# One transformer block, its expert layer and two closing norms: shorter VectorE steps, gate logits as extra columns, joint register loads, another order of the first loads

## The chip, the cores and the metric

One core of one Trainium2 chip runs the whole program in one launch. The engines are TensorE (PE, with its weight loads PEld), VectorE (DVE), ScalarE (ACT), GpSimd (POOL) and SyncE (SP), which issues most DMAs. The metric is the device time of one launch in microseconds (us). Three runs of the kernel before took 548.27, 551.81 and 552.53 us, the median is 551.81.

## The reference

Input are 16 sequences of 256 tokens with 128 features. Two sublayers follow each other, each closed by a norm over the features:

```python
x = layernorm(x + attn1(x))        # 16 heads of 8, 4 key/value heads, rms norm and rope on q and k,
                                   # scores = tanh(qk / sqrt(8) / 50) * 50, causal softmax, @ w_o
x = layernorm(x + ffn(x))
# ffn(x), over all 4096 tokens in 16 batches of 256 rows of the kernel:
hn = layernorm(x) * ln1_g + ln1_b
q, k, v = hn @ wq + bq, hn @ wk + bk, hn @ wv + bv       # 16 heads of 8, blocks without a mask
x = x + softmax(q k^T / sqrt(8)) v @ wo + bo
hn2 = layernorm(x) * ln2_g + ln2_b
e = argmax(hn2 @ gate_w + gate_b)                        # one of 8 experts for each token
return x + (relu(hn2 @ w1[e] + b1[e]) @ w2[e] + b2[e])
```

## The kernel before

The work is cut into 16 batches of 256 tokens and, for the experts, 39 slots of 128 rows. Each batch n passes six stages, whose steps carry a letter: a (transpose, q/k/v projection, rope, rms norm), b (scores, tanh, exp and mask of the first attention), c (its values, output projection, residual and norm statistics), d (second projection, maxima of the scores), e (exponentials of the second attention) and f (its values, output projection, residual, gate logits, argmax, rank of each token in its expert, scatter of the rows to DRAM). Steps g belong to a slot s: load of 128 rows that share an expert and of that expert's first weight, transpose, two products with a ReLU between, residual, norm, scatter to the output. Four plans (`p_plan`, after batches 7, 11, 14 and 15) turn the counts so far into a table of slots, `slots`; the first three give slots 0 to 8, 9 to 16 and 17 to 22, the last gives slots 23 to 38.

The order is written out: the table `ORDER` gives every step of every batch or slot a number, `pipeline` walks the steps in that order for each engine, and each engine runs its own steps strictly one after the other. Between engines, and between two dependent instructions of one engine, semaphores are waited for. `w_fill` steps are products of a constant tile that nobody reads.

PSUM has two rings of two buffers, `ring_s` for scores and `ring_p` for the rest, and two single tiles: `out1` for stage c and `out2` for stage f. All of stage f of a batch goes through `out2`: values (`f_pv`), transposes (`f_ob`, `f_oT`), projection (`f_y`), transpose of the result (`f_hT`), gate logits (`f_gate`) and ranks (`f_rank`). So `f_pv` of batch n+1 waits until VectorE has added the ranks of batch n (`rb1` of `f_place`).

From `f_y` to the ranks the chain is: DVE `f_r` (residual, L1413); then on one side `f_mo` (statistics, L1315, L1319) and POOL `f_pow` (L1668 to L1671), on the other PE `f_hT` (L982), ACT `f_hTc` (L1163), PE `f_gate` (L990); both meet in DVE `f_pick`, one step of seven instructions (`lg` L1430, `top` L1434, `rev` L1437, `top2` L1441, `hot` L1443), each waiting for the one ahead. Then PE `f_rank` (L998) and DVE `f_place` (`rb` L1450, `place` L1455, `pos` L1460). Likewise `a_split` (L1270 to L1277), `normalise` in `c_o` and `f_o` (L1302, L1305) and `moments` (L1315, L1319) are steps of several dependent instructions.

At the start SP issues the identity, the tokens of batch 0 and six pieces of the first weight, then the biases, then the tokens of batches 1 to 3; ACT issues the tables and the other weights. PE and DVE begin with a wait for all of the first weight:

```python
            pe.wait_ge(qkv1_in, 16 * len(QKV1))
```

In a slot, POOL computes the reciprocal root (`g_rs`, L1705), DVE the normed row (`g_y`, L1554), and POOL scatters it (`g_out`, L1710). The numbers of row and expert are read from `slots` into registers, one at a time for slots below 23 and four at a time (`load_slots`, L614) from there on.

## Time and profile before

| | |
|---|---|
| median of three runs | 551.81 us (548.27 to 552.53) |
| the profiled execution | 550.07 us |
| its span, from the first instruction to the last | 548.3 us |
| busy in the span: PE, DVE, ACT, POOL | 488.7, 433.9, 404.6, 346.7 us |
| instructions | 15131 |
| moved by DMA | 36.44 MB, 66 GB/s on average |

A row of the trace gives the start in us from the span's start, the busy time in us, the engine, the line of the kernel, the operation, and output<-input; `xN` merges N instructions that stood in one run. In square brackets stands how long the engine had been idle before it and what it had waited for last. PEld is the weight load of TensorE, SPq and ACTq are the sequencers that issue DMAs. Rows of groups give total busy time and mean nanoseconds of one, and behind the bar the idle time ahead of the group with its causes. PEclk is the granted TensorE clock as a part of full speed.

### The profile page before, as it was taken

What the parts mean: (1) busy time and instruction counts of PE and PEld (TensorE: products, weight loads), DVE (VectorE), ACT (ScalarE), POOL (GpSimd) and SP (SyncE); (2) the same over time, 40 slices, a digit from 0 to 9 for tenths busy, and PEclk for the clock granted to TensorE, in tenths of its full rate; (3) what the DMA queues carried; (4) which work ended last, traced back from release to release, by engine and by line L of the source; (5) the groups of instructions that cost most, each with busy time, mean ns of one, the idle gap of its engine ahead of it and who ended that gap; (6) DMA issues with size and microseconds to landing.
All of it is one profiled execution on the core that took longest, in us unless ns stands there. A gap on an engine that the chain in (4) does not pass through costs nothing. (4 is left out here: it accounts for less than half of the span.)

```text
span 548.3 us, 15131 instructions
## 1 busy us (share of the span) xinstructions
PE 488.7 (89%) x5301; PEld 302.8 (55%) x5301; DVE 433.9 (79%) x1153; ACT 404.6 (74%) x566; POOL 346.7 (63%) x665
## 2 busy tenths in 40 slices
PE   3589899999999999999999999999999989979981
PEld 2345454545555554554546556575555747669871
DVE  1638889889999899898989889999998968573542
ACT  1299769899999997888897989886877536425650
POOL 4257744568668757657747686686667264584664
PEclk9789899999999999999999999999999989998996
DMA  5802000000000000100022140001062094556530
GB/s 135 251 13 81 11 2 1 13 7 19 20 12 24 22 13 22 32 11 21 32 67 62 43 133 12 7 27 47 31 166 62 11 318 154 140 170 191 171 93 13
DMA packets 32915, 36.44 MB, mean 66 GB/s; under 512 B 8338, under 2 KB 24888, under 8 KB 32712
## 3 DMA queue, kind: packets, MB, share of 16 engines
q1 hardware_dynamic: 28796, 27.71, 17.7%
q0 software_dynamic: 2784, 6.43, 3.4%
q10 hardware_dynamic: 1260, 1.32, 0.8%
q8 instruction: 44, 0.72, 0.6%
q14 instruction: 31, 0.25, 0.2%
HBM read 22.51 MB, written 13.23 MB: 65 GB/s over the span
## 5 line engine op out<-in xcount | busy, mean ns | idle before, releaser
L1394 DVE TENSOR_REDUCE mx<-ring_s 128x4 f32<-128x1024 f32 x128 | 153.0, 1218 | 14.0 <-PE ring_s L922 12.5
L1150 ACT ACTIVATE p<-ring_s 128x1024 f32<-128x1024 f32 x128 | 126.3, 1029 | 20.7 <-PE ring_s L940 20.2
L1096 ACT ACTIVATE p<-ring_s 128x1024 f32<-128x1024 f32 x96 | 97.4, 1029 | 13.5 <-PE ring_s L826 12.7
L1629 POOL TENSOR_SCALAR_AFFINE_SELECT p<-p 128x512 f32<-128x512 f32 (+1 forms) x96 | 74.6, 793 | 48.4 <-ACT p L1102 48.1
L1102 ACT ACTIVATE p<-p 128x2048 f32<-128x2048 f32 x64 | 94.6, 1491 | 1.7 <-issue 1.2
L954 PE MATMUL out<-p,v 128*32 128x256 f32 x1024 | 67.2, 388 | 0.2 <-DVE rb L1450 0.2
L1710 POOL DMA_INDIRECT out<-t_y,t_row x39 | 40.1, 1028 | 19.6 <-DVE t_y L1554 12.5
L922 PE MATMUL ring_s<-kc,qs 32*128 32x256 f16 x512 | 48.5, 277 | 3.8 <-DVE mx L1394 1.0
L1633 POOL TENSOR_SCALAR stack<-stack 128x256 f16<-128x256 f16 (+2 forms) x80 | 29.3, 386 | 33.3 <-DVE stack L1277 18.7
L778 PE MATMUL ring_p<-blank 128*128 128x256 f16 x184 | 40.5, 303 | 10.0 <-DMA w_qkv<-in_L_attn_w_v 9.2
L940 PE MATMUL ring_s<-qs,kc 32*128 32x256 f16 x512 | 45.2, 273 | 2.6 <-DMA qs<-mT 1.2
L1058 PE MATMUL ring_p<-w_down,t_midT 128*128 x312 | 44.1, 285 | 0.0
L839 PE MATMUL out<-p,v 128*32 128x256 f32 x512 | 41.3, 394 | 1.3 <-POOL p L1629 0.7
L954 PEld LDWEIGHTS out<-p,v 128*32 128x32 f32 x1024 | 28.2, 110 | 24.3 <-issue 10.8
L1699 POOL DMA_INDIRECT routed_rows<-row,pos x32 | 33.7, 1054 | 9.8 <-issue 7.5
L826 PE MATMUL ring_s<-qs,kT 32*128 32x512 f16 x192 | 36.5, 384 | 3.6 <-ACT p L1096 1.5
L1058 PEld LDWEIGHTS ring_p<-w_down,t_midT 128*128 128x128 f32 x312 | 38.0, 192 | 1.0
L1705 POOL TENSOR_TENSOR t_rs<-t_ve,small 128x1 f32<-128x1 f32 x39 | 22.3, 575 | 24.0 <-DVE t_ve L1547 23.6
L922 PEld LDWEIGHTS ring_s<-kc,qs 32*128 32x128 f16 x512 | 14.8, 92 | 31.2 <-issue 12.2
L778 PEld LDWEIGHTS ring_p<-blank 128*128 128x128 f16 x184 | 17.4, 108 | 25.8 <-issue 11.1
L1172 ACT ACTIVATE t_hT<-ring_p,ln_cols 128x128 f32<-128x128 f32 x39 | 17.9, 463 | 16.3 <-PE ring_p L1031 15.8
L940 PEld LDWEIGHTS ring_s<-qs,kc 32*128 32x128 f16 x512 | 16.2, 93 | 23.3 <-issue 6.2
(211 smaller groups left out, 1047.5 us busy)
## 6 DMA issues: line engine op xcount, KB each, us to landing
w_up<-in_L_ffn_w SPq DMA_DIRECT2D x39, 256.0 KB, 3.0
routed_rows<-padrow SPq DMA_DIRECT2D x8, 660.0 KB, 5.4
t_row<-routed_rows SPq DMA_DIRECT2D x39, 132.0 KB, 2.4
xs<-in_L_attn_x SPq DMA_DIRECT2D x16, 128.0 KB, 2.2
pick_bits<-in_c_pick SPq DMA_DIRECT2D x1, 1024.0 KB, 5.4
routed_rows<-padrow SPq DMA_DIRECT2D x7, 132.0 KB, 2.1
out<-t_y,t_row POOLq DMA_INDIRECT x39
routed_rows<-row,pos POOLq DMA_INDIRECT x32, 2.6
```

Source lines behind the costliest of these rows:

```text
L778: nc.tensor.matmul(spare[:, 0:256], blank[:, 0:P], blank[:, 0:256], start=True, stop=True)
L839: nc.tensor.matmul(out1[32 * c:32 * c + 32, half * S:(half + 1) * S], v1[:, n % 2, 0, i, v, :], p1[:, 3 * half + g, j * 512 + v * S:j * 51 ...
L922: mm = nc.tensor.matmul(bank(f"d_mx{j}", n)[:, z * 512 + g * S:z * 512 + (g + 1) * S], qs2[32 * i:32 * i + 32, n % 2, 2 * k + g, t * P:(t ...
L940: mm = nc.tensor.matmul(bank(f"e_sc{u}", n)[:, j * 512 + v * S:j * 512 + (v + 1) * S], kc2[32 * i:32 * i + 32, n % 2, g, keys * P:(keys + ...
L954: mm = nc.tensor.matmul(out2[32 * c:32 * c + 32, half * S:(half + 1) * S], v2[:, n % 2, keys, 8 * half + 2 * c + v, :], p2[:, u, at:at + S ...
L1058: mm = nc.tensor.matmul(bank("g_down", s)[:, 0:D], t_midT[:, s % 2, c * P:(c + 1) * P], w_down[:, bass.ds(e * FF + c * P, D)], start=False ...
L1096: nc.scalar.activation(p1[:, u], bank(f"b_sc{u}", n)[:], ACT.Tanh, scale=float(ISQ / CAP)).then_inc(b_s.sem, 1)
L1102: nc.scalar.activation(at, at, ACT.Exp, scale=CAP).then_inc(b_x.sem, 1)
L1150: nc.scalar.activation(p2[:, u], bank(f"e_sc{u}", n)[:], ACT.Exp, scale=float(ISQ)).then_inc(e_s.sem, 1)
L1394: nc.vector.tensor_reduce(mx2[:, t, 2 * pair:2 * pair + 2, 2 * k:2 * k + 2], bank(f"d_mx{j}", n)[:].rearrange("p (z g s) -> p z g s", z=2, ...
L1629: nc.gpsimd.affine_select(out=w, in_=w, compare_op=ALU.is_ge, fill=0.0, base=0, pattern=[[0, w.shape[1]], [1, P]], channel_multiplier=-1). ...
L1710: pool.indirect_dma_start(out=out_d, out_offset=bass.IndirectOffsetOnAxis(ap=t_row[:, s % 8, 2 * D:2 * D + 1].bitcast(I32), axis=0), in_=t ...
```

## The change

Five things change, and `ORDER` is another table throughout.

1. Steps of several dependent instructions become steps of one: `a_split` becomes `a_qn`, `a_hi`, `a_lo`; `c_o` and `f_o` give up their reciprocals to `c_rec` and `f_rec`; statistics become `c_st`, `c_mo`, `f_st`, `f_mo`; `f_pick` becomes `f_lg`, `f_top`, `f_rev`, `f_top2`, `f_hot`; `f_place` becomes `f_rb0`, `f_rb1`, `f_place`, `f_pos`. The order can put other work between them.
2. The transpose of the result, its copy and the gate product (`f_hT`, `f_hTc`, `f_gate`) go. The logits of the residual come as 8 more columns of the second projection (384 to 392 columns), scaled by one new VectorE instruction for each half batch into 8 more columns of `x1`; those of the attention's output come as 8 more columns of its projection (128 to 136), whose weight `w_out2 @ w_gate` is made once by `p_fold4` and `p_fold5`. The residual sum then has 136 columns, of which 8 are the logits before the norm's scale.
3. Registers are loaded four at a time for all slots.
4. First loads: PE waits for the identity and the tokens alone before its first transpose, the first weight is split over both issuing queues, the tokens of batches 1 and 2 go ahead of the other weights, and those go to SP. Constants are waited for later (`p_init`, `c_pow`).
5. The reciprocal root of the first two batches on VectorE has 9 instructions where it had 11.

The rings of PSUM and `out1`, `out2` are as before. The diff without the order's numbers, cut:

```diff
@@ lists of steps
-ON_TENSOR = set("... f_y f_hT f_gate f_rank ...")
+ON_TENSOR = set("... f_y f_rank ... p_fold4 p_fold5 ...")
@@ tiles
+DE = D + E
-        w_qkv2 = sb("w_qkv2", [P, 3 * D])
-        w_out2 = sb("w_out2", [P, D])
+        w_qkv2 = sb("w_qkv2", [P, 3 * D + E])
+        w_out2 = sb("w_out2", [P, DE])
-        w_gate = sb("w_gate", [P, E])
+        w_gate = w_qkv2[:, 3 * D:]
-        x1 = sb("x1", [P, 4, T, D])
+        x1 = sb("x1", [P, 4, T, DE])
-        r2 = sb("r2", [P, 2, T, D])
+        r2 = sb("r2", [P, 2, T, DE])
...
@@ registers
         def load_slots(engine, which, s, top):
-            s -= (s - JOINED) % FOUR
+            _, lo, hi = PLANS[plan_of(s)]
+            first = s - (s - lo) % FOUR
+            last = min(first + FOUR, hi)
...
@@ SyncE
-            for j, (dst, src) in enumerate(QKV1):
+            sp.dma_start(*EYE).then_inc(eye_in, 16)
+            load_x(0)
+            for dst, src in QKV1[0:2]:
                 sp.dma_start(dst, src).then_inc(qkv1_in, 16)
-                if j == 0:
-                    load_x(0)
-            for dst, src in BIASES:
+            load_x(1)
+            load_x(2)
+            sp.dma_start(*CONSTS[0]).then_inc(consts_in, 16)
+            for dst, src in WEIGHTS + BIASES:
                 sp.dma_start(dst, src).then_inc(weights_in, 16)
+            sp.dma_start(*CONSTS[1]).then_inc(consts_in, 16)
+            load_x(3)
@@ TensorE
-            pe.wait_ge(qkv1_in, 16 * len(QKV1))
...
             def a_xT(n):
+                if n == 0:
+                    pe.wait_ge(eye_in, 16)
...
             def a_qkv(n):
+                if n == 0:
+                    pe.wait_ge(qkv1_in, 16 * len(QKV1))
...
-                nc.tensor.matmul(bank(f"d_qkv{t}", n)[:, 0:3 * D], hnT[:, t * P:(t + 1) * P], w_qkv2[:],
+                nc.tensor.matmul(bank(f"d_qkv{t}", n)[:, 0:3 * D + E], hnT[:, t * P:(t + 1) * P], w_qkv2[:],
                                  start=True, stop=True).then_inc(d_t.sem, 1)
...
-                    mm = nc.tensor.matmul(out2[:, t * D:(t + 1) * D], oT2[:, t * P:(t + 1) * P], w_out2[:],
+                    mm = nc.tensor.matmul(out2[:, t * DE:(t + 1) * DE], oT2[:, t * P:(t + 1) * P], w_out2[:],
                                           start=False, stop=(t == T - 1))
                 mm.then_inc(f_t.sem, 1)
-            def f_hT(n):
-                pe.wait_ge(f_v.sem, f_v.upto(n, "x2"))
-                for t in range(T):
-                    mm = nc.tensor.transpose(out2[:, t * P:(t + 1) * P], r2[:, n % 2, t, :], eye)
-                mm.then_inc(f_t.sem, 1)
-
-            def f_gate(n):
-                pe.wait_ge(f_s.sem, f_s.upto(n, "hT"))
...
+            def p_fold4(n):
+                pe.wait_ge(fold_v.sem, fold_v.upto(0, "sum"))
+                claim("p_fold4", n)
+                nc.tensor.transpose(bank("p_fold4", n)[:, 0:D], w_out2[:, 0:D], eye)
+                nc.tensor.transpose(bank("p_fold4", n)[:, D:2 * D], b_out2[:, 0:D], eye).then_inc(fold_t.sem, 1)
+
+            def p_fold5(n):
+                pe.wait_ge(gain_s.sem, gain_s.upto(0, "turned"))
+                claim("p_fold5", n)
+                nc.tensor.matmul(bank("p_fold5", n)[:, 0:E], t_y[:, 0, :], w_gate, start=True, stop=True)
...
@@ ScalarE
-            for dst, src in CONSTS:
-                act.dma_start(dst, src).then_inc(consts_in, 16)
-            for dst, src in WEIGHTS:
-                act.dma_start(dst, src).then_inc(weights_in, 16)
+            for dst, src in QKV1[4:] + QKV1[2:4]:
+                act.dma_start(dst, src).then_inc(qkv1_in, 16)
+            act.dma_start(*ROPE).then_inc(rope_in, 16)
...
-            def f_hTc(n):
-                act.wait_ge(f_t.sem, f_t.upto(n, "hT"))
-                nc.scalar.copy(h2T[:], out2[:, 0:S]).then_inc(f_s.sem, 1)
@@ VectorE
+                nc.vector.tensor_scalar(x1[:, n % 4, t, D:], bank(f"d_qkv{t}", n)[:, 3 * D:3 * D + E], rl1[:, n % 2, 0, t:t + 1],
+                                        None, ALU.mult)
...
-                nc.vector.tensor_tensor(r2[:, n % 2], out2[:, 0:T * D].rearrange("p (t d) -> p t d", t=T), x1[:, n % 4],
+                nc.vector.tensor_tensor(r2[:, n % 2], out2[:, 0:T * DE].rearrange("p (t d) -> p t d", t=T), x1[:, n % 4],
                                         ALU.add).then_inc(f_v.sem, 1)
...
-            def f_pick(n):
-                dve.wait_ge(f_t.sem, f_t.upto(n, "gate"))
+            def f_lg(n):
+                dve.wait_ge(f_v.sem, f_v.upto(n, "x2"))
                 dve.wait_ge(f_p.sem, f_p.upto(n, "rstd"))
...
-                    last = nc.vector.scalar_tensor_tensor(lg[:, t, :], out2[:, t * E:(t + 1) * E], rl3[:, t:t + 1],
+                    last = nc.vector.scalar_tensor_tensor(lg[:, t, :], r2[:, n % 2, t, D:], rl3[:, t:t + 1],
                                                           b_gate[:, t, :], ALU.mult, ALU.add)
                 last.then_inc(f_v.sem, 1)
+
+            def f_top(n):
                 dve.wait_ge(f_v.sem, f_v.upto(n, "lg"))
                 nc.vector.tensor_reduce(top[:], lg[:], X, ALU.max).then_inc(f_v.sem, 1)
+
+            def f_rev(n):
                 dve.wait_ge(f_v.sem, f_v.upto(n, "top"))
...
```

What `ORDER` makes of it at three places. The first is PE at the start of the program (`blank` marks the fillers; `xs` are the tokens, `w_qkv,xT` the first projection, `identh,stack` the transposes of q and k, `qs,kT` the first scores). Before:

```order
L778 MATMUL ring_p<-blank 128x256
L784 MATMUL ring_p<-ident,xs 128x128 x2
L778 MATMUL ring_p<-blank 128x256 x6
L791 MATMUL ring_p<-w_qkv,xT 128x192 x2
L778 MATMUL ring_p<-blank 128x256 x5
L784 MATMUL ring_p<-ident,xs 128x128 x2
L778 MATMUL ring_p<-blank 128x256 x11
L791 MATMUL ring_p<-w_qkv,xT 128x192 x2
L778 MATMUL ring_p<-blank 128x256 x4
L784 MATMUL ring_p<-ident,xs 128x128 x2
L778 MATMUL ring_p<-blank 128x256
L802 MATMUL ring_p<-identh,stack 128x128 x8
```

and now:

```order
L796 MATMUL ring_p<-blank 128x256 x10
L804 MATMUL ring_p<-ident,xs 128x128 x2
L813 MATMUL ring_p<-w_qkv,xT 128x192 x2
L796 MATMUL ring_p<-blank 128x256 x2
L804 MATMUL ring_p<-ident,xs 128x128 x2
L796 MATMUL ring_p<-blank 128x256
L813 MATMUL ring_p<-w_qkv,xT 128x192 x2
L796 MATMUL ring_p<-blank 128x256 x6
L824 MATMUL ring_p<-identh,stack 128x128 x8
L796 MATMUL ring_p<-blank 128x256 x3
L832 MATMUL ring_p<-identh,stack 128x128 x2
L848 MATMUL ring_s<-qs,kT 128x512 x2
```

Fillers that stood behind the first transposes stand ahead of them, and the transpose of batch 2's tokens no longer stands ahead of batch 0's q and k.

The second is DVE in stage f of batch 2, from the logits to the one-hot row. Before, one block:

```order
L1430 SCALAR_TENSOR_TENSOR lg<-out,rl,b_gate 128x8 x2
L1434 TENSOR_REDUCE top<-lg 128x2
L1437 SCALAR_TENSOR_TENSOR rev<-lg,top,small 128x8 x2
L1441 TENSOR_REDUCE top<-rev 128x2
L1443 TENSOR_TENSOR hot<-rev,top 128x16
L1227 COPY v<-ring_p 128x8x2x8
L1230 TENSOR_TENSOR rot<-ring_p,rope 128x320
```

Now (`lg` and three instructions of batch 7's rope stand just ahead; `qs` and `kc` are copies for batch 4, `rec` and `o` belong to the first attention of batch 5, `mx` to the maxima of batch 4):

```order
L1256 TENSOR_TENSOR sw<-ring_p,rope 128x40x4
L1494 TENSOR_REDUCE top<-lg 128x2
L1327 COPY qs<-ring_p 128x1024
L1336 RECIPROCAL rec<-out 128x32
L1499 SCALAR_TENSOR_TENSOR rev<-lg,top,small 128x8 x2
L1342 TENSOR_TENSOR o<-out,rec 128x256
L1332 COPY kc<-ring_p 128x1024
L1505 TENSOR_REDUCE top<-rev 128x2
L1509 TENSOR_TENSOR hot<-rev,top 128x16
L1446 TENSOR_REDUCE mx<-ring_s 128x2x2
L1516 TENSOR_TENSOR rb<-out,rb 128x16
```

Between the links of the chain stand instructions of three other batches.

The third is POOL behind the last scatter of rows to DRAM, where only slots are left (`t_rs` is `g_rs`, `out_0` the output). Before:

```order
L1699 DMA routed_rows<-row,pos 34688x264 x2
L1710 DMA out_0<-t_y,t_row 4096x128
L1705 TENSOR_TENSOR t_rs<-t_ve,small 128x1 x2
L1710 DMA out_0<-t_y,t_row 4096x128 x2
L1705 TENSOR_TENSOR t_rs<-t_ve,small 128x1 x2
L1710 DMA out_0<-t_y,t_row 4096x128
L1705 TENSOR_TENSOR t_rs<-t_ve,small 128x1
L1710 DMA out_0<-t_y,t_row 4096x128 x2
L1705 TENSOR_TENSOR t_rs<-t_ve,small 128x1
L1710 DMA out_0<-t_y,t_row 4096x128
```

and now:

```order
L1772 DMA routed_rows<-row,pos 34688x264 x2
L1778 TENSOR_TENSOR t_rs<-t_ve,small 128x1 x2
L1783 DMA out_0<-t_y,t_row 4096x128
L1778 TENSOR_TENSOR t_rs<-t_ve,small 128x1
L1783 DMA out_0<-t_y,t_row 4096x128
```

The last two rows then alternate. Before, a root stands directly ahead of its own slot's scatter for slots 23, 24, 25, 28, 31 and 32; now it does so for none, since the root of the next slot stands between the two.

## Rows read from the trace of the kernel before

**Rows 1.** The page's first line.

```profile
span 548.3 us, 15131 instructions
```

**Rows 2.** Windows: stretch, length, busy PE, PEld, DVE, ACT, POOL (xcount), PEclk, DMA, GB/s.

```profile
0.00:26.00 26.00, 10.95 (x53) 8.16 (x53) 9.17 (x39) 3.95 (x9) 9.59 (x23) 0.87 0.70 182
107.00:483.00 376.00, 355.74 (x4104) 211.07 (x4104) 333.49 (x850) 303.88 (x390) 253.00 (x492) 1.00 0.19 57
483.00:549.00 66.00, 46.96 (x368) 43.15 (x366) 28.15 (x119) 27.66 (x86) 37.93 (x47) 0.90 0.42 122
```

**Rows 3.** Timeline of stage f: ranks of batch 4, values of batch 5, ranks of batch 15.

```profile
203.10 0.37 DVE L1450 TENSOR_TENSOR rb<-out,rb 128x16 f32<-128x16 f32 x2
204.52 1.07 PE L954 MATMUL out<-p,v 128*32 128x256 f32 x16
482.04 0.37 DVE L1450 TENSOR_TENSOR rb<-out,rb 128x16 f32<-128x16 f32 x2
```

**Rows 4.** Timeline of the start, first 27 us, PE and POOL.

```profile
9.21 0.40 PE L778 MATMUL ring_p<-blank 128*128 128x256 f16 x1 [9.21 <-DMA w_qkv<-in_L_attn_w_v]
11.11 1.49 PE L791 MATMUL ring_p<-w_qkv,xT 128*128 128x192 f32 x4
18.22 0.69 PE L784 MATMUL ring_p<-ident,xs 128*128 128x128 f32 x2 [4.60 <-DMA xs<-in_L_attn_x]
19.25 1.19 POOL L1633 TENSOR_SCALAR stack<-stack 128x256 f16<-128x256 f16 x4 [3.43 <-DVE stack L1277]
24.37 0.61 PE L802 MATMUL ring_p<-identh,stack 128*128 128x128 f16 x8
26.05 0.39 PE L826 MATMUL ring_s<-qs,kT 32*128 32x512 f16 x2 [0.85 <-DVE kT L1288]
```

**Rows 5.** DMA issues of the first weight: KB each, median us to landing; and their issuing.

```profile
w_qkv<-in_L_attn_w_q SPq DMA_DIRECT2D x4, 16.0 KB, 5.1
1.72 2.71 SPq L694 DMA_DIRECT2D w_qkv<-in_L_attn_w_q  x4
4.47 1.80 SPq L694 DMA_DIRECT2D w_qkv<-in_L_attn_w_k  x1
```

**Rows 6.** Groups of instructions by line over the whole span.

```profile
L982 PE MATMUL out<-ident,r 128*128 128x128 f32 x32 | 6.6, 287 | 0.4 <-DVE r L1413 0.3
L990 PE MATMUL out<-w_gate,h2T 128*128 128x8 f32 x64 | 9.4, 255 | 0.3 <-issue 0.3
L893 PE MATMUL ring_p<-w_qkv,hnT 128*128 128x384 f32 x64 | 26.4, 510 | 0.5 <-issue 0.5
L1163 ACT COPY h2T<-out 128x256 f32<-128x256 f32 x16 | 5.9, 366 | 5.0 <-PE out L982 4.9
L1375 DVE TENSOR_SCALAR v<-ring_p,rl 128x128 f32<-128x128 f32 x32 | 11.0, 342 | 0.0
```

**Rows 7.** Timeline of DVE in batch 4, the end of its argmax chain.

```profile
200.88 0.17 DVE L1441 TENSOR_REDUCE top<-rev 128x2 f32<-128x16 f32 x1
201.09 0.17 DVE L1443 TENSOR_TENSOR hot<-rev,top 128x16 f16<-128x16 f32 x1
201.18 0.35 DVE L1302 RECIPROCAL rec<-out 128x32 f32<-128x32 f32 x1
```

**Rows 8.** POOL's groups from 494 us on, and its timeline there.

```profile
L1710 POOL DMA_INDIRECT out<-t_y,t_row x19 | 19.3, 1018 | 12.6 <-DVE t_y L1554 9.5 <-issue 3.1
L1705 POOL TENSOR_TENSOR t_rs<-t_ve,small 128x1 f32<-128x1 f32 x18 | 10.3, 576 | 6.5 <-DVE t_ve L1547 6.3
500.37 0.61 POOL L1705 TENSOR_TENSOR t_rs<-t_ve,small 128x1 f32<-128x1 f32 x1 [4.65 <-DVE t_ve L1547]
511.08 1.03 POOL L1710 DMA_INDIRECT out<-t_y,t_row  x1 [1.19 <-DVE t_y L1554]
533.76 1.03 POOL L1710 DMA_INDIRECT out<-t_y,t_row  x1 [0.37 <-issue]
```

**Rows 9.** Waits: total us, times, longest us.

```profile
DVE rec L1302 <- PE out L852: 5.2, 3, 4.2
```

More of the change, by code:

```diff
@@ new lines @@
+    "p_bT": (186,),
+    "p_bTc": (208,),
+    "p_bias": (144,),
+    "p_bias2": (171,),
+    "p_fold0": (50,),
+    "p_fold1": (104,),
+    "p_fold2": (113,),
+    "p_fold3": (130,),
+    "p_fold4": (158,),
+    "p_fold5": (166,),
+    "p_folds0": (69,),
+    "p_folds1": (110,),
+    "p_gain": (34,),
+    "p_init": (415,),
+    "p_parts": (399,),
+    "p_plan": (1445, 2082, 2461, 2542),
+    "p_rows": (1186,),
+    "p_scale": (90,),
+    "p_turn": (119,),
+    "p_turned": (164,),
+    "q_pad0": (2340,),
@@ L534, in post_ln_block @@
         c_p = steps("c_p", "more minus rstd x1")
[L535 to L537 removed]
+        gain_s = steps("gain_s", "gain b1 b2 w1 w2 bv turned")
+        fold_t = steps("fold_t", "x0 x1 x2 x3 x4 x5")
+        fold_v = steps("fold_v", "b1 b2 w1 w2 sum wg bg top rest middle less bo")
         MAXES = " ".join(f"max{j}" for j in range(8))
@@ L551, in post_ln_block @@
         e_s = steps("e_s", " ".join(f"exp{j}" for j in range(8)))
-        f_t = steps("f_t", "pv0 pv1 pv2 pv3 ob oT y hT gate rank")
-        f_s = steps("f_s", "sum oT hT")
+        f_t = steps("f_t", "pv0 pv1 pv2 pv3 ob oT y rank")
+        f_s = steps("f_s", "sum oT")
         f_v = steps("f_v", "rec o x2 st mv lg top rev top2 hot rb0 rb1 place pos")
@@ L682, in a_load @@
                 wait(sp, c_v, n - 4, "res")
-                if n > 0:
+                if n > 3:
                     load_x(n)
```

471 lines of the change are left out of this document (244 added, 227 removed), and 141 rows, old and new, of the table ORDER.

## The prediction

> **What bounds the kernel now.** I read the windows first, then the timeline of stage f, the start and the end. The profiled execution took 550.07 us, of which 548.3 us are the span [rows 1] and 1.8 us lie around it; the median of the runs is 551.81 us, 1.7 us more. In the stretch from 107 to 483 us, where batches follow each other, PE is busy 355.74 of 376 us (95%), DVE 333.49 (89%), ACT 303.88 (81%) at full PE clock [rows 2]. No engine is free enough to be ignored, and none is quite full. What ties the batches together is the tile `out2`: the ranks of batch 4 are added at 203.10 us, and the first values of batch 5, which need the tile, start at 204.52, 1.05 us after the addition ended [rows 3]. From the ranks of batch 4 to those of batch 15 it takes 482.04 - 203.10 = 278.9 us, 25.4 us for each of 11 batches [rows 3]. So a batch costs about one pass through `out2`, filled with the work of its neighbours. Before that lies a start in which PE is busy 10.95 of 26 us at a mean clock of 0.87 [rows 2], so partly at the lower of the two levels, and behind it an end of 66 us with slots only, PE busy 46.96 us [rows 2].
>
> **The start.** PE begins at 9.21 us, when the last piece of the first weight has landed, and starts the projection of batch 0 at 11.11, with a transpose and fillers between [rows 4]. Now these stand ahead of the wait. The weight's six pieces are split: ACT issues w_k, w_v and two of the four w_q. By the issues' own times [rows 5] w_k takes 1.80 us and a w_q 2.71 / 4 = 0.68; with w_v priced as a w_q, the last issue begins some 0.8 + 1.8 + 2 x 0.68 = 4.0 us into the span and lands 5.1 us later, at 9.1. The projection so starts near 9.1 and not at 11.11: 2.0 us. The bound for the landing is no better than the old wait (a gain of 1.7) and, if two queues halve it, 6.5 us (4.6).
> The stack of batch 0 is ready at 19.25 + 1.19 = 20.44 us, but its transposes start at 24.37, because PE first waited for the tokens of batch 1 until 18.22 and then ran the steps behind them [rows 4]. Now those tokens are issued fifth on SP and not behind all biases, and the transpose of batch 2 no longer stands ahead: 3.9 us. The root has two instructions less on DVE, 0.2 us each by the spacing of the chain in rows 7: 0.4 us. Against it, the rope now stands behind the root, so POOL's sum of the rope is exposed: I take 1.0 us, a little under POOL's four copies of the stack with 1.19 [rows 4]. Sum: 2.0 + 3.9 + 0.4 - 1.0 = 5.3 us earlier first scores than 26.05 [rows 4]. I take **5.3**, with bounds 2 and 8. The other weights now queue on SP behind the first; they are needed only after the first scores, and if they are late, that is a rival below.
>
> **The middle, PE.** Gone are 32 transposes with 6.6 us and the gate products with 9.4 us of busy time [rows 6]. New are 8 columns on 384 of the second projection, 26.4 x 8 / 384 = 0.55 us [rows 6], the same again for the wider output projection, and `p_fold4`, `p_fold5` once, four small products of about 0.29 us [rows 6]. Net some -14 us, nearly all between 100 and 483 us: 3.5% of PE's work there.
> **ACT** loses 16 copies, 5.9 us, and with them 5.0 us of waits for PE [rows 6]; 1.5% to 2%.
> **DVE, links.** The spacing of the argmax chain shows what a dependent instruction costs: `top2` starts at 200.88 and `hot`, which needs it, at 201.09, 0.21 us later and 0.04 us after its end; `rec`, which needs neither, starts 0.09 us after `hot`, while that still runs [rows 7]. A dependent successor thus costs 0.12 us more than an independent one. Counted in the two orders without root, plans and slots, there are 288 such links; 236 stand back to back before, 135 now. 101 x 0.12 = 12.1 us less.
> The Trainium skill (VectorE: DVE Perf Modes, "The DRAIN you can't avoid") says that the next instruction does not start until the pipeline of the last is empty, and its rules for authors advise few instructions rather than few semaphores. By that rule the links would save nothing, and this sum would be 0 where the row gives 12.1 us; the row's `rec` starts before `hot` ends, so I go by the row.
> **DVE, new instructions.** 32 scalings of 8 logits columns. The trace has none; below, the spacing of an independent 16-element instruction, 0.09 us [rows 7], above, the 128-column scaling from the same PSUM tile, 0.34 us [rows 6]. Nearest in size and source is the rank addition, 0.37 us for two [rows 3], so 0.18: +5.9 us, bounds 2.9 and 10.9. Net -6 us, 1.8% of 333.
> **Sum of the middle.** The chain from residual to logits loses transpose, copy and product, but still goes through POOL's root, so its latency falls little by itself; I let it fall with the engines' work. PE 3.5%, DVE 1.8%, ACT 2%: 2% of 376 us is **7.5 us**. Bounds: 0, if the pass through `out2` keeps its length; 15, if each of 15 passes loses 1 us.
> Joint register loads I cost at nothing: the reads move from SP and PE, one every fourth slot and four times as long, and the tokens' and weights' loads are issued several slots ahead, which hides them; if that cover went, the first slot of a plan would wait for four reads instead of one.
>
> **The end.** Six slots stand alone on POOL: root, then the row on DVE, then the scatter after an idle 1.19 us, so 0.58 + 1.19 + 1.03 + 0.04 = 2.84 us. Where the next root is ahead, the scatter waits 0.37 us, 2.02 us in all [rows 8]. In the new order none stands alone: 6 x 0.82 = **4.9 us**. POOL's idle there is 12.6 + 6.5 us, of which 4.65 is one wait for the first rows of the last plan and stays [rows 8]. Bounds: 0, if the loads of rows become the wait that is late next; 9, if POOL only alternates. PE would need 47 us for what it does in that stretch [rows 2], so it is no bound before that.
>
> **Sum.** 550.07 - 5.3 - 7.5 - 4.9 = 532.4 us. **Forecast 532.**
>
> **Rivals.** *Links save nothing (0.13).* If a dependent and an independent successor cost DVE the same, it has 5.9 us more work. Then its passes grow by 1.8% of 376, 6.7 us, where I took 7.5 off: 550.1 - 5.3 + 6.7 - 4.9 = 546.6. Against it: the spacing in [rows 7]. For it stands the rule of the Trainium skill named above.
> *The split chain becomes hostage (0.09), the slower side.* Place: DVE, from `lg` to `rb1`, in batches 1 to 3, 5, 6 and 8 to 11. Before, nothing stood inside the argmax block; now `rec` and copies of other batches do, and they can wait for PE. Such a wait of `rec` took 5.2 / 3 = 1.7 us [rows 9]. It lies on the pass through `out2`, so it delays the next batch in full. With one such wait and 0.7 us of foreign work in each of 9 passes that is 22 us: 550.1 - 5.3 - 4.9 + 22 = 562. From 1.2 us in each of 15 passes (18 us) on, the whole gain is gone. Against it: that wait occurred only three times in the whole trace.
> *The pass is shorter than the work says (0.15).* The transpose-copy-product path was often the later of the two that met in the logits; without it each of 15 passes loses 1 us more than I count: 532 - 15 = 517.
> *The loads eat the start (0.11).* Weights behind tokens on SP delay the first projections of stage d, and only 1 us of the start is left: 536.7.
> The forecast keeps 0.52.
>
> **Numbers.** A run of this kernel can't tell a change of less than 1%, about 5.5 us, from none. Forecast, shorter pass and late loads are faster by more than that (0.52 x 0.97 + 0.15 + 0.11 x 0.9), and half of the links' case is: 0.81. Within 1%: 0.10. Slower: 0.09. Range 517 to 547: it takes in the shorter pass and the links' case, and leaves out the hostage chain.
>
> **What would show it.** First scores near 20.7 us, and not 26. The first `rec` or `kc` after `hot` start before its end, and DVE busy near 428 us, not 434; PE near 475. The distance between rank additions near 24.8 us on average from batch 4 to 15. Behind the last plan, scatters every 2.0 us with idle of 0.4 ahead. Wrong I would be if DVE showed long idle ahead of `rev`, `rec` or `rb` inside the chain, if DVE's busy time rose, or if POOL at the end waited for rows from DRAM instead of for DVE.

## The result, and the profile after

The changed kernel takes 542.83 us (median of 20 runs, 539.12 to 550.95), the kernel before, run beside it, 548.37 us. The ratio is 0.9893, 95% interval 0.9865 to 0.9922: about 1.1% faster, where 3.6% was forecast. Times here are medians over all executions; ratios leave out slow ones, more than 1.5% above the fastest of their kernel, four of the changed kernel's 20. The profiled execution took 539.99 us, 538.3 of them span.

The page of the changed kernel, answering [rows 1], and its clock in 40 slices:

```profile
span 538.3 us, 14817 instructions
PE 482.6 (90%) x5228; PEld 290.7 (54%) x5228; DVE 432.5 (80%) x1183; ACT 401.4 (75%) x551; POOL 348.0 (65%) x665
PEclk7589799999999899999999999999999997999996
```

PE lost 6.1 us of busy time and not 14, DVE 1.4 and not 6. The windows that answer [rows 2], of the start, of an equally long middle and of the end (busy us of PE, its weight loads, DVE, ACT, POOL; then PE's clock, DMA share, GB/s):

```profile
0.00:26.00 26.00, 15.87 (x64) 8.44 (x64) 12.81 (x46) 8.67 (x13) 9.90 (x24) 0.65 0.65 170
102.00:478.00 376.00, 351.77 (x4059) 202.80 (x4055) 332.14 (x871) 300.20 (x374) 251.90 (x490) 0.99 0.19 58
478.00:538.30 60.30, 44.91 (x368) 41.56 (x368) 28.98 (x124) 28.22 (x87) 38.54 (x48) 0.93 0.44 130
```

In the middle DVE is busy 332.14 us for 333.49 before, PE 351.77 for 355.74, ACT 300.20 for 303.88 [rows 2]. The rank additions of batches 0, 4 and 15, from DVE's timeline:

```profile
101.58 0.37 DVE L1516 TENSOR_TENSOR rb<-out,rb 128x16 f32<-128x16 f32 x2
204.80 0.17 DVE L1516 TENSOR_TENSOR rb<-out,rb 128x16 f32<-128x16 f32 x1
477.56 0.17 DVE L1516 TENSOR_TENSOR rb<-out,rb 128x16 f32<-128x16 f32 x1
```

Before, the first stood at 106.48 us, the last at 482.04 [rows 3]. So the start gave 4.9 us; the middle, from first to last, takes 376.0 us where it took 375.6; and what follows takes 60.7 us where it took 66.3, 5.6 less. **Start and end gave about what was forecast, the middle gave nothing.** These parts explain the 10.1 us between the two profiled executions (550.07 and 539.99 us); the medians are only 5.5 us apart, since the first profile lies 1.7 us above its median and the second 2.8 below. A second profile of the changed kernel (541.09 us) has its first rank addition at 100.54 us, 375.8 us of middle and 63.0 behind it.

From batch 4 to 15 it is 272.8 us, 24.8 per batch, the very number forecast, and from batch 0 to 4 6.6 us longer than before. That is the mark and not the speed: when the ranks of batch 4 are added, 51 of DVE's 128 maxima are done in the new order, and 48 were in the old one. At batches 0 and 15 the two orders have done the same number, 16 and 128, so the whole middle can be compared.

### The profile page after: what moved, and what is told of

Its sections match the earlier page's. It is cut to its first block, busy times and chain, and to the rows that moved or that the text cites. A ratio compares the mean times of both kernels' runs of the same rounds, so it can differ in the third digit from the quotient of the medians.

```text
span 538.3 us, 14817 instructions
## 1 busy us (share of the span) xinstructions
PE 482.6 (90%) x5228; PEld 290.7 (54%) x5228; DVE 432.5 (80%) x1183; ACT 401.4 (75%) x551; POOL 348.0 (65%) x665
## 4 chain that ended last, share of the span: by engine, by line
PE 36%; DVE 23%; issue 8%; POOL 5%; DMA 4%; ACT 2%; SPq 1%; POOLq 0%; ACTq 0%; DVEq 0%
DVE mx L1446 7%; PE out L976 6%; PE ring_s L944 4%; PE ring_s L962 3%; PE ring_p L1078 3%; DMA t_row<-routed_rows 3%; PE out L861 2%; PE ring_p L1066 2%; PE ring_p L796 2%; PE ring_p L915 2%; PE ring_s L848 2%; DMA out<-t_y,t_row 1%; PE ring_p L922 1%; PE out L874 1%; DVE lg L1488 1%
## 5 line engine op out<-in xcount | busy, mean ns | idle before, releaser
L1446 DVE TENSOR_REDUCE mx<-ring_s 128x4 f32<-128x1024 f32 x128 | 153.8, 1219 | 14.1 <-PE ring_s L944 12.9
L1173 ACT ACTIVATE p<-ring_s 128x1024 f32<-128x1024 f32 x128 | 126.4, 1029 | 18.0 <-PE ring_s L962 17.1
L1700 POOL TENSOR_SCALAR_AFFINE_SELECT p<-p 128x512 f32<-128x512 f32 (+1 forms) x96 | 75.1, 796 | 51.7 <-ACT p L1121 51.1
L796 PE MATMUL ring_p<-blank 128*128 128x256 f16 x181 | 43.8, 304 | 6.2 <-DVE sw L1257 3.1
L962 PE MATMUL ring_s<-qs,kc 32*128 32x256 f16 x512 | 46.7, 272 | 1.9 <-DMA qs<-mT 0.6
L976 PEld LDWEIGHTS out<-p,v 128*32 128x32 f32 x1024 | 28.0, 110 | 23.8 <-issue 10.5
L848 PE MATMUL ring_s<-qs,kT 32*128 32x512 f16 x192 | 38.4, 402 | 1.6 <-DVE kT L1322 0.5
L796 PEld LDWEIGHTS ring_p<-blank 128*128 128x128 f16 x181 | 16.5, 104 | 28.2 <-issue 16.2
```

The lines of the kernel that those rows point to most:

```text
L796: nc.tensor.matmul(spare[:, 0:256], blank[:, 0:P], blank[:, 0:256], start=True, stop=True)
L848: mm = nc.tensor.matmul(bank(f"b_sc{u}", n)[:, j * 512:(j + 1) * 512], kT1[32 * i:32 * i + 32, n % 2, keys * P:(keys + 1) * P], rows, star ...
L962: mm = nc.tensor.matmul(bank(f"e_sc{u}", n)[:, j * 512 + v * S:j * 512 + (v + 1) * S], kc2[32 * i:32 * i + 32, n % 2, g, keys * P:(keys + ...
L976: mm = nc.tensor.matmul(out2[32 * c:32 * c + 32, half * S:(half + 1) * S], v2[:, n % 2, keys, 8 * half + 2 * c + v, :], p2[:, u, at:at + S ...
L1173: nc.scalar.activation(p2[:, u], bank(f"e_sc{u}", n)[:], ACT.Exp, scale=float(ISQ)).then_inc(e_s.sem, 1)
L1446: nc.vector.tensor_reduce(mx2[:, t, 2 * pair:2 * pair + 2, 2 * k:2 * k + 2], bank(f"d_mx{j}", n)[:].rearrange("p (z g s) -> p z g s", z=2, ...
```

## Experiments

Times are medians; ratios are to the kernel before, run on the same chip. "Middle" is from the first to the last rank addition in each profile, with DVE's busy and idle time in it and the time for which PE's granted clock stood at the lower level, 0.50. Line numbers of the experiments are shifted by a few lines.

| kernel | us | ratio, 95% interval | middle | DVE busy | DVE idle | at 0.50 |
|---|---|---|---|---|---|---|
| before | 548.4 | 1 | 375.6 | 333.1 | 42.5 | 3.4 |
| changed | 542.8 | 0.9893 (0.9865–0.9922) | 376.0 | 332.1 | 43.9 | 10.2 |
| changed, again | 540.7 | 0.9866 (0.9833–0.9899) | 375.8 | 331.5 | 44.2 | 10.2 |
| no_mid_fill | 542.5 | 0.9909 (0.9872–0.9945) | 375.5 | 331.9 | 43.6 | 23.9 |
| pick_joined | 570.4 | 1.0422 (1.0325–1.0519) | 406.4 | 337.1 | 69.3 | 53.3 |
| pick_dve | 553.9 | 1.0072 (1.0016–1.0127) | 385.8 | 334.7 | 51.1 | 28.7 |
| links_undone | 573.9 | 1.0474 (1.0386–1.0561) | 407.0 | 342.1 | 64.9 | 44.4 |
| cols_none | 539.3 | 0.9850 (0.9774–0.9927) | 374.1 | 329.3 | 44.8 | 6.8 |
| cols_on_act | 556.1 | 1.0183 (1.0102–1.0263) | 387.7 | 328.5 | 59.2 | 17.1 |
| cols_old_order | 555.9 | 1.0130 (1.0075–1.0184) | 383.4 | 339.2 | 44.3 | 20.5 |
| old_order_no_cols | 558.7 | 1.0174 (1.0122–1.0225) | 387.9 | 336.4 | 51.5 | 27.3 |
| old_order_work_back | 559.5 | 1.0201 (1.0151–1.0251) | 384.8 | 338.8 | 46.0 | 13.7 |
| gain_work_back | 554.2 | 1.0111 (1.0078–1.0145) | 391.8 | 332.7 | 59.0 | 20.5 |
| tail_alone | 549.1 | 0.9990 (0.9941–1.0038) | 377.8 | 332.4 | 45.4 | 17.1 |

**Is PE's work the limit of the middle?** The first theory was that the middle follows PE's work; its rivals, that DVE's queue sets it.

```diff
+KEPT = tuple(_r for _r in ORDER["w_fill"] if not 415 < _r < 2500)
+ORDER["w_fill"] = KEPT
```

> The changed kernel without its filler products on PE from the end of the first batch to the last ones (some 130 of 229 fillers and some 30 us of PE's busy time go; nothing reads what they write). Theory C (PE's work sets the length of the middle, as the prediction assumed when it let the middle fall with the work): PE loses 8% of its work there, and the kernel takes 505 to 530 us. Theory A or B (DVE's queue and the chain through out2 set it, and PE's freed time is only filled): 540 to 548 if the granted clock stays at 0.99, and 560 or more if PE falls to the lower clock.

No change in the time. PE's busy time in the middle fell to 339.37 us:

```profile
100.29:475.83 375.54, 339.37 (x3910) 195.71 (x3923) 331.92 (x871) 299.24 (x374) 252.72 (x491) 0.97 0.19 58
```

Two effects cancel in it. From the ranks of batch 4 to those of batch 7 PE's clock stood at 0.50 for 17.1 us, in the changed kernel never; first without the fillers, then the changed kernel (its clock is the third number from the end):

```profile
200.06:272.24 72.18, 65.55 (x712) 32.05 (x712) 61.11 (x149) 57.39 (x69) 51.45 (x102) 0.88 0.08 23
204.80:271.27 66.47, 63.54 (x752) 33.10 (x752) 59.65 (x149) 57.56 (x69) 51.29 (x102) 1.00 0.08 25
```

These three passes take 5.7 us longer, the other twelve together 6.2 us less. So the unchanged total does not show that such work is free: without it the passes get shorter where the clock holds, and longer where it falls.

**Does the split chain cost or pay?** In the changed kernel the first maximum (`top`) and the pick (`hot`) of batch 3 lie 3.3 us apart, with copies and a reciprocal of other batches between; before, they lay 0.9 apart:

```profile
173.08 0.17 DVE L1494 TENSOR_REDUCE top<-lg 128x2 f32<-128x16 f32 x1
173.29 1.08 DVE L1499 SCALAR_TENSOR_TENSOR rev<-lg,top,small 128x8 f32<-128x8 f32 x2
174.40 0.17 DVE L1505 TENSOR_REDUCE top<-rev 128x2 f32<-128x16 f32 x1
174.49 0.68 DVE L1332 COPY kc<-ring_p 128x1024 f16<-128x1024 f16 x1
175.09 0.68 DVE L1327 COPY qs<-ring_p 128x1024 f16<-128x1024 f16 x1
175.68 0.35 DVE L1336 RECIPROCAL rec<-out 128x32 f32<-128x32 f32 x1
176.07 0.42 DVE L1342 TENSOR_TENSOR o<-out,rec 128x256 f32<-128x256 f32 x1
176.41 0.17 DVE L1509 TENSOR_TENSOR hot<-rev,top 128x16 f16<-128x16 f32 x1
176.69 1.23 DVE L1446 TENSOR_REDUCE mx<-ring_s 128x4 f32<-128x1024 f32 x1
```

First the pick was joined and the ranks moved forward with it, then the pick alone, then nearly all chains:

```diff
 # pick_joined
+f_top, f_rev, f_top2, f_hot: ranks f_lg + 0.1 ... f_lg + 0.4
+f_rank, f_rb0, f_rb1: ranks at most f_lg + 5.5, + 8.5, + 8.6
 # pick_dve: the first line alone
 # links_undone
+_join("f_lg", "f_top", "f_rev", "f_top2", "f_hot")
+_join("a_qn", "a_hi", "a_lo", after="a_kT")
+_join("c_rec", "c_o"); _join("f_rec", "f_o")
+_join("c_r", "c_st", "c_mo"); _join("f_r", "f_st")
+_join("f_st", "f_mo", after="f_ln"); _join("f_rb0", "f_rb1", "f_place")
```

> The changed kernel, but the four short steps behind the logits (top, rev, top2, hot) stand together on DVE again, right behind the logits, and the ranks on PE and the rank additions on DVE follow at the distance that they had in the kernel before. Theory A (the chain split over DVE's queue lengthens the pass through out2: from the first maximum to the pick it now takes 2.5 us instead of 0.85 in ten of 16 batches): that time falls back to about 0.85 us, the time from the first to the last rank addition falls from 376.0 us by 6 to 12, and the kernel takes 531 to 537 us. Theory B (DVE's own time is the limit, and independent neighbours save it): about 40 links are back to back again, 40 x 0.12 = 4.8 us more for DVE, 545 to 548 us. Theory C (the pass is limited by PE's work, wherever the pick stands): no change, 541 to 545.

> The changed kernel, but top, rev, top2 and hot stand together right behind the logits on DVE; the ranks on PE and the rank additions keep their places. (With the ranks moved forward as well, PE waited 34 us for the pick.) Theory A (foreign work inside the split chain lengthens the pass through out2): the pick is ready earlier, PE never waits for it, and the kernel takes 538 to 541 us. Theory D (where the ranks stand in PE's queue sets the pass, so that the split chain costs nothing, and what it saves on DVE is real): 4 x 10 links back to back cost DVE 4.8 us, and the kernel takes 544 to 549 us. Rival (DVE has the room): 541 to 545.

> The changed kernel, but nearly all short chains on DVE stand together again: rotated head and its two parts, reciprocal and product, residual, statistics and moments, the pick, the two rank additions and the place. Theory B (a dependent neighbour costs DVE 0.12 us more, and DVE's own time sets the middle): about 100 links x 0.12 = 12 us more, 551 to 556 us. Theory D (the links save what the trace shows, overlap 7.6 us and small gaps 2.1 us, but waits between the engines take the gain up): 543 to 550. Theory A (the split chains only delay others): 530 to 541.

All three are slower than the changed kernel, by their ratios some 29, 10 and 32 us, so theory A, that joining the pick shortens the pass, falls. pick_joined changed two things at once: with the ranks early, PE's weight loads waited 18.6 us for the pick.

```profile
PEld out L1013 <- DVE hot L1517: 18.6, 14, 3.0
```

pick_dve and links_undone are the cleaner ones, though in them too the joined steps move forward in DVE's queue. The latter has 249 back-to-back links where the changed kernel has 135, and DVE's busy time in its middle is 10.0 us more, 0.09 per link. But its idle time grew by 21 us too, most of it ahead of the maxima:

```profile
103.10:510.08 406.98, 365.68 (x4046) 207.06 (x4059) 342.12 (x872) 301.10 (x374) 252.74 (x487) 0.95 0.17 53
DVE mx L1465 <- PE ring_s L963: 28.0, 40, 2.6
```

**What do the new columns cost?** The 32 scalings were left out (the logits then lack that part, and tokens go to other experts), then moved to ACT.

```diff
-nc.vector.tensor_scalar(x1[:, n % 4, t, D:], bank(f"d_qkv{t}", n)[:, 3 * D:3 * D + E], rl1[:, n % 2, 0, t:t + 1],
-                        None, ALU.mult)
 # cols_on_act adds, one step and a half behind d_b:
+act.wait_ge(d_v.sem, d_v.upto(n, f"qkv{t}"))
+nc.scalar.activation(x1[:, n % 4, t, D:], ..., ACT.Identity, scale=rl1[:, n % 2, 0, t:t + 1])
```

> The changed kernel without the 32 new scalings of 8 columns on DVE; the columns stay zero, so the logits lack that part and the routing is another one. It bounds what that work costs. Theory B (DVE's own time is the limit): 32 x 0.134 = 4.3 us less, 537 to 540 us. Theory D (waits in the order of the queues fill what is saved): 541 to 545.

> The changed kernel, but the 32 new scalings of 8 logits columns run on ACT, behind DVE's reading of the same bank, and not on DVE. DVE gets back their time, 4.3 us by spacing in the trace; ACT gets 32 x about 0.2 = 6.4 us more. Theory B (DVE's own time is the limit): 536 to 540 us. Theory A (the chain and its waits are the limit, not the work): no change, 541 to 545. Rival (ACT's wait for DVE, in line ahead of exponentials, becomes the new wait, and it holds PE's ring bank longer): 546 to 560.

Left out, DVE is busy 2.8 us less and the middle 1.9 us shorter; the total, 539.3 us, is not told apart from the changed kernel's. Nor is the middle: single_loads below, which has the scalings, took the same 374.1 us, both with 6.8 us at 0.50. On ACT they cost 13 us: DVE is relieved by 3.6 us, but ACT now waits in line ahead of the exponentials:

```profile
ACT x L1169 <- DVE v L1440: 10.9, 13, 2.1
```

**Work or order?** The next run gives the changed work the order of before: every table entry of before, with the chains' links side by side, and the logits' three steps dropped.

```diff
-ORDER = { ... of the changed kernel }
+ORDER = { ... of the kernel before }
+f_pick -> f_lg, f_top, f_rev, f_top2, f_hot   (rank + 0.1 each; a_split, c_o, f_o, c_mo, f_mo, f_place likewise)
+del ORDER["f_hT"], ORDER["f_hTc"], ORDER["f_gate"]
```

> All instructions of the changed kernel (logits as columns, joint register loads, new first loads), but in the order of the kernel before: every chain of DVE stands together, slots' roots at the end too. It separates the order from the work. The prediction's step (PE 14 us, ACT 6 us and DVE -6 us less work, and the middle falls with the mean of the engines): without the split, DVE has 4.3 us more and PE and ACT less, so the middle falls by 3 to 5 us from 375.6, and the kernel takes 538 to 544 us. Theory D (only DVE's queue and the waits in it count; what PE and ACT save is worth nothing): the middle takes 376 to 384 us, the end 66 as before, the start falls by 3 to 5, and the kernel takes 546 to 556.

The window of its middle:

```profile
106.34:489.77 383.43, 352.97 (x4003) 202.53 (x4016) 339.16 (x872) 300.28 (x375) 251.84 (x491) 0.97 0.18 57
```

So in that order the new work makes the middle 7.9 us **longer** and DVE 6.1 us busier, though PE and ACT have less to do; the new order takes 7.1 us of DVE and 7.5 us of the middle off again. The two parts of the change cancel there. The first scores come at 24.25 us in it, so the gain of the start is the order's as well, not that of the loads alone.

Why does the work cost 7.9 us in that order? Two explanations were tried: the scalings on DVE, and that PE, with less to do, falls to the lower clock (in that middle it stood at 0.50 in four stretches, 20.5 us in all, in the kernel before in one of 3.4).

```diff
 # old_order_no_cols: the two lines of cols_none out
 # old_order_work_back, gain_work_back: 10 fillers more per batch, 4 behind the residual, 6 at the logits
 # gain_work_back: with the later first scaling of gain_later below
+ORDER["w_fill"] = tuple(sorted(ORDER["w_fill"] + (415, 415, 415, 415, 443, ...)))
```

> The changed kernel's instructions in the order of the kernel before, without the 32 scalings of 8 columns (the logits lack that part, and the routing is another one). In that order the new work made the middle 7.9 us longer, and DVE 6.1 us busier. Theory D with the scalings as the cause: the middle falls from 383.4 us by 4 to 6, the total from 555.9 to 550 to 552. Rival J (the joint loads and PE at the lower clock are the cause): the middle stays at 381 to 384, the total at 553 to 556.

> The changed kernel's instructions in the order of the kernel before (555.9 us), with 160 more filler products on PE, 10 per batch, about where the transposes and the gate products stood that the change took out; nothing reads what they write. Theory K (the work that was taken from PE let its clock fall: in the middle it ran five times for 4 to 10 us at the lower level, and in the kernel before once): the dips go, the middle falls from 383.4 us to 375 to 378, and the kernel gets faster by useless work, 547 to 550 us. Theory D (DVE's queue alone): the fillers change nothing, 554 to 558. Rival (PE's work counts after all): 16 us of fillers make it 560 to 572.

> The changed kernel with the later first scaling and the same 160 fillers, four behind each residual of stage f and six behind the logits. Theory K: the dips at 176 and 444 us get shorter, 2 to 4 us less than the 538.6 to 539.6 us of the kernels with the later first scaling. Rival (the dips stand behind waits that fillers don't fill, and the order has no room for them): 540 to 548.

Neither gave the 7.9 us back. Without the scalings DVE's busy time fell by 2.8 us and the middle did not (its profile took 561.9 us, for a median of 558.7). With the fillers two stretches at 0.50 went, but another came at the end of the middle. In the changed kernel with the later scaling the same fillers cost 15 us (554.2 for 538.6 to 539.6), for 17 us more of PE's busy time in the middle, so PE's queue has no room at those places.

The kept traces show where the 7.9 us lie: in the passes that hold the stretches at the lower clock. From the ranks of batch 5 to those of batch 6, before and then in cols_old_order:

```profile
228.82:254.31 25.49, 23.77 (x278) 12.39 (x277) 21.76 (x52) 20.91 (x26) 18.37 (x38) 1.00 0.06 20
228.94:256.77 27.83, 26.08 (x272) 12.19 (x271) 22.48 (x53) 20.71 (x25) 17.33 (x37) 0.88 0.05 16
```

The four passes with such a stretch take 6.4 us more than in the kernel before, the other eleven 1.5 together. Without the scalings, five such passes take 12.4 us more and the other ten nothing. With the fillers, three take 5.8 us more and the other twelve 3.4, which would be the fillers' own price. So theory K has the place right: DVE's 6.1 us of new work cost little where PE's clock held. PE also comes 0.7 to 2.3 us later just ahead of each of these stretches. Whether that or the work taken from PE lets the clock fall there **stays open**.

**The end.**

```diff
+for _s in (23, 24, 25, 28, 31, 32):
+    ORDER["g_rs"][_s] = ORDER["g_out"][_s] - 0.5
+    ORDER["g_rs"][_s + 1] = max(ORDER["g_rs"][_s + 1], ORDER["g_out"][_s] + 0.25)
```

> The changed kernel, but behind the last plan the roots of slots 23, 24, 25, 28, 31 and 32 stand alone on POOL again, right ahead of their own scatter, as in the kernel before. Theory E (each such root exposes DVE's way to the row, 0.82 us): the time behind the last rank addition grows from 60.7 to 65.6 us, and the kernel takes 546 to 549 us. Rival (that stretch is set by the loads of rows and by PE, and POOL's order is worth nothing): 541 to 545.

By the ratios it takes some 5 us more than the changed kernel, and the time behind the last rank addition is 67.8 us for 60.7 and 63.0 in the changed kernel's two profiles. POOL's scatters behind it, in the changed kernel and then in this one (busy, mean ns, then idle ahead and who ended it):

```profile
L1783 POOL DMA_INDIRECT out<-t_y,t_row x24 | 24.6, 1026 | 7.4 <-issue 5.7 <-DVE t_y L1625 1.5 <-POOL row L1751 0.2
```

```profile
L1789 POOL DMA_INDIRECT out<-t_y,t_row x24 | 24.7, 1030 | 19.0 <-DVE t_y L1631 15.3 <-issue 3.6 <-POOL row L1757 0.2
```

The idle time ahead of scatters that DVE's row ends is 15.3 us with roots alone and 1.5 with the next root ahead. Theory E holds.

**The start, the root and the register loads.** In the changed kernel the first scores are computed at 16.90 us, but ACT's first tanh has to wait behind a step that needs the last constants:

```profile
5.60 0.89 PE L813 MATMUL ring_p<-w_qkv,xT 128*128 128x192 f32 x4 [1.06 <-DMA w_qkv<-in_L_attn_w_q]
16.90 0.61 PE L848 MATMUL ring_s<-qs,kT 32*128 32x512 f16 x2 [0.47 <-DVE kT L1322]
19.53 0.20 ACT L1139 ACTIVATE gain<-ln_cols 128x1 f32<-128x1 f32 x1 [6.50 <-DMA small<-in_c_small]
20.22 1.91 ACT L1115 ACTIVATE p<-ring_s 128x1024 f32<-128x1024 f32 x2
```

Three candidates for a better kernel were made from what the trace showed:

```diff
 # gain_later
+ORDER["p_gain"], ORDER["p_fold0"], ORDER["p_folds0"] = (62,), (71,), (73.5,)
 # root_first: c_p and f_p as "... rstd minus ...", the power ahead of the negated mean
 # single_loads: four = FOUR if s >= JOINED else 1
 # gain_root: gain_later and root_first; gain_single: gain_later and single_loads
```

> The changed kernel, but the scaling of the first columns, which waits on ACT for the last constants until 19.5 us, stands behind the first two tanh and the first exponential of batch 0 instead of ahead of them, and its product and addition on PE and DVE two score steps later. Theory S (ACT's wait for the constants, while scores lie ready from 17.5 us on, delays the start): the first tanh starts at 17.6 us instead of 20.2, the first rank addition comes 2 to 3 us earlier, and the kernel takes 539 to 541 us. Rival (the start is set by PE at the lower clock up to 32 us, or by the weights that land until 27 us): the first rank addition stays within 1 us and so does the time, 542 to 544.

> The changed kernel, but on POOL each of the two roots per batch stands ahead of the negated mean and not behind it, so that the root is ready one instruction earlier (spacing 0.15 to 0.6 us). Theory D (DVE's wait for POOL's root ahead of the logits, 10 times with 6.8 us in all, lies on the path): this wait falls to 3 or 4 us and the kernel takes 538 to 541 us. Rival (the wait has slack behind it): 541 to 545.

> The changed kernel with both the later first scaling and the root ahead of the negated mean. Theories S and D together: 4 us from the start and 2 to 4 from the root, 535 to 538 us. If the wait for the root has slack: 538 to 540. If the earlier start has slack behind it too: 541 to 545.

gain_later 538.6 us, ratio 0.9834 (0.9746–0.9922); the first tanh came at 17.66, 2.6 us earlier, and the first rank addition at 100.39 us. The changed kernel's second profile has 100.54, but with PE at the full clock up to there; tail_alone, which starts as the changed kernel does and, like gain_later, had 10.2 us at 0.50 around 58 us, has 102.89. So at a like clock the later scaling gives 2.5 us at that mark; the middle, with 17.1 us at 0.50, took 2.2 us of it back (378.2 us). root_first 543.4 us, 0.9882 (0.9838–0.9926): nothing. DVE's wait for POOL's root fell less than expected, and it was not on the path; first the changed kernel's, then root_first's:

```profile
DVE lg L1488 <- POOL rl L1744: 6.8, 10, 1.1
```

```profile
DVE lg L1488 <- POOL rl L1743: 5.3, 9, 1.0
```

gain_root 539.6 us, 0.9835 (0.9792–0.9879). single_loads first gave 539.4 us, 0.9835 (0.9769–0.9902), which looked like a gain, so it was run again beside the changed kernel:

> The changed kernel, but for the slots ahead of the last plan every register is loaded by itself again on SP and PE, as in the kernel before. The prediction's step (joint loads cost and save nothing): 541 to 545 us. Rival L (the joint loads hold PE: in the trace PE's transposes of slots wait 6.6 us for issue, up to 3.5 us once): 536 to 540.

> The changed kernel itself once more, on the chip on which the next three run, so that they can be held against it. 541 to 545 us, ratio 0.986 to 0.993.

> Single register loads for the slots ahead of the last plan, once more, beside the changed kernel itself. Rival L (joint loads of four registers stand in PE's queue: between two transposes of slots PE once waited 3.4 us for issue, where single loads leave 0.7): 2 to 4 us below the run beside it, ratio 0.981 to 0.986. The prediction's step (nothing): the same as the run beside it within 1 us.

> The changed kernel with the later first scaling and with single register loads. If both effects are real and add: 4 and 3 us below the changed kernel, 535 to 537 us, ratio 0.976 to 0.980. If the start is given back in the middle (there it took 378.2 us where the changed kernel takes 376.0): 538 to 540.

Side by side, the changed kernel took 540.7 us and single loads 541.4, 0.9874 (0.9832–0.9916): no difference. gain_single took 539.3 us, 0.9842 (0.9812–0.9873). It and the other kernels with the later scaling beat the kernel before by 1.6%; against the changed kernel their intervals overlap, so a gain over that is not shown.

## Why the prediction was right or wrong, step by step

- **The start, 5.3 us: 4.9 at the first rank addition, by luck.** The 5.3 were for the first scores, and those came 9.2 us earlier (16.90 us for 26.05), as the weight landed so early that the projection ran at 5.60 us, not 9.1. ACT's 6.50 us wait for the constants, which the sum did not have, took some 3 us back: the first tanh came at 20.22 us, 6.3 earlier than before. Another 1.8 us went in a stretch at the lower clock (last section) that the second profile does not have; there the first rank addition is 5.9 us earlier.
- **PE, -14 us.** The removed 16.0 us and the added work were counted rightly, but fillers took 4.9 us more (L796 43.8 us for 40.5; their four-part form 3.5 for 1.9), and products that ran at the lower clock took longer. -6.1 in all, -4.0 in the middle.
- **ACT:** -3.7 us in the middle, by 1.2%, where 1.5% to 2% was taken.
- **DVE, new instructions, +5.9 us: near by luck.** The old order with the new work is +6.1, but the scalings are 2.8 of it, by the runs that leave them out, in either order. The rest is the logits' own instruction, whose change the sum put at nothing: it now reads SBUF and takes 8.9 us for 5.7 (last section). A scaling is followed after 0.13 us by the next instruction; 0.18 was taken.

```profile
44.00 0.22 DVE L1425 TENSOR_SCALAR x<-ring_p,rl 128x8 f32<-128x8 f32 x1
44.13 0.34 DVE L1427 TENSOR_SCALAR v<-ring_p,rl 128x128 f32<-128x128 f32 x1
```

- **DVE, links, -12.1 us: a little less.** The new order takes 7.1 us off DVE's busy time for 101 links, and undoing 114 put 10.0 on. But the 0.12 us were a spacing, and that holds the short gap behind an instruction, which busy time leaves out: gaps under 0.1 us fell from 10.5 us in the middle of the old order to 7.3, and rose to 10.3 with the links undone. Together that is 0.10 and 0.11 us each. The Trainium skill's rule (VectorE: DVE Perf Modes, "The DRAIN you can't avoid"), by which they would save nothing, is not what these runs show.
- **The sum of the middle, -7.5 us: the step that failed.** I let the middle fall by the mean of what three engines lose, with the pass through `out2` as the tie and PE at an unchanged clock. It gave 0. The tie was not one: in the kernel before, the values of stage f waited for the rank additions once in the whole run (us in all, times, longest).

```profile
PE out L954 <- DVE rb L1450: 0.2, 1, 0.2
```

DVE's own time, with the short gaps, did fall by 4.8 us (344.2 to 339.4), but its longer waits grew by 5.2 (31.4 to 36.6): the logits now wait 6.8 us for POOL's root, 1.8 before, and `rec` 8.3 us for PE's values, 5.2 before [rows 9].
- **Joint register loads, nothing:** right, by the two runs side by side, although PE's one longest wait in the middle, 3.4 us, stands behind such a load.
- **The end, -4.9 us: -5.6, and -3.3 by the changed kernel's second profile.** Right within that spread, and undone it costs some 5. The scatters did not come every 2.0 us but every 2.3 and 2.4 on average in the two profiles, for 2.6 before.
- **The rivals.** Links save nothing: refuted. The split chain as hostage: the place was right (the pick takes 1.5 to 4.3 us in eleven batches, for 0.8 to 1.4), the sign was not; joined alone it is some 10 us slower. A shorter pass: not seen. Loads that eat the start: in part, by another way, the constants on ACT, whose wait costs 2.5 us at the first rank addition; the rival had 4.3.

## What to carry to other kernels

Where engines run fixed queues, don't average what each engine saves: see which waits grow instead, and how long the clock stood low. Compare pass by pass, since a total that does not move can hide two effects, as it did without the fillers. A change that brings new work and a new order is two changes; run the new work in the old order to see each. And price a link with the gap behind it, which busy time leaves out.
